# Positions added to x in SBUF by DMAs, ScalarE normalising, and v's products last in a step of the second stage

## The edit

The positions no longer come as patches through TensorE. A plane of positions for all channels is added to x in `plane_a`: for the first 9 rows by VectorE, from a copy loaded on ScalarE's queue; for the rest by adding transfers from DRAM on GpSimd's queue, two for each piece of 8 rows, once its x has landed. Five pieces of x are asked for at the start, each further one when q of an even step has been stored. The bias goes into ScalarE's seed. ScalarE normalises in four operations of 128 x 128, in place of VectorE's one of 128 x 512, and VectorE's reciprocal of even steps comes one tap later. The small loads are issued by GpSimd. In the second stage TensorE makes v after s, and ScalarE copies v first in the next step.

```diff
-    framed = np.zeros((2, H + 2, W + 2), np.float32)
-    framed[:, 1:H + 1, 1:W + 1] = np.stack([rho, theta])
-    shifts = [framed[a, j // 3:j // 3 + H, j % 3:j % 3 + W].reshape(PIX) for a in range(2) for j in range(TAPS)]
-    rows = np.zeros((QUAD, PIX), np.float32)
-    rows[0:2 * TAPS + 1] = np.stack(shifts + [np.ones(PIX, np.float32)])
-
-
-    rows_high = (rows.view(np.uint32) & np.uint32(0xFFFFF000)).view(np.float32)
-    rows_low = rows - rows_high
-    patches = np.concatenate([rows_high, rows_high, rows_low, rows_low], 0)
-    parity = np.stack([k % 2 == 0, k % 2 == 1], 1).astype(np.float32)
-    return {"squares": squares, "head_of": head_of, "head_cols": head_of.T.copy(), "patches": patches,
-            "parity": parity}
+    position = np.tile(np.stack([rho, theta]).reshape(2, PIX), (C // 2, 1)).astype(np.float32)
+    return {"squares": squares, "head_of": head_of, "head_cols": head_of.T.copy(), "position": position}
...
+        position_rows = ring[:, 0:3, :].rearrange("p s n -> p (s n)")[:, 0:(PIECE + 1) * W]
...
+            load_rows(slice(ROWS + 1, PIECE + 1), x_in[0])
             sp.dma_start(squares[:, 0:2, :], squares_d[:, 0:2, :]).then_inc(squares_in, 16)
-            load_rows(slice(ROWS + 1, PIECE + 1), x_in[0])
             load_piece(1)
-            load_piece(2)
             for i, name in enumerate(WEIGHTS):
                 sp.dma_start(nat[:, i, :], w[name]).then_inc(loads, 16)
             sp.dma_start(squares[:, 2:, :], squares_d[:, 2:, :]).then_inc(loads, 16)
-            sp.dma_start(head_of[:, :], head_of_d).then_inc(loads, 16)
-            sp.dma_start(head_cols, head_cols_d).then_inc(loads, 16)
-            for name in VECTORS:
-                if name != "conv_b":
-                    load_vector(name, loads)
-            sp.dma_start(scale8[:, :], w["scale_s"].rearrange("h a b -> h (a b)")).then_inc(loads, 16)
-            sp.dma_start(taps1[:, :], w["W_dw"].rearrange("c o a b -> c (o a b)")).then_inc(loads, 16)
-            for n in range(3, PAIRS):
+            for n in range(2, pieces_ahead):
                 load_piece(n)
...
+                if t % 2 == 0 and t // 2 + pieces_ahead < PAIRS:
+                    load_piece(t // 2 + pieces_ahead)
...
                 pe.wait_ge(loads, 16 * n_setup)
+                pe.wait_ge(small_loads, 16 * n_small)
...
-                pe.wait_ge(patch_chain, 4)
-                moved(pe, patch_in, t)
+                pe.wait_ge(center_tap_set, 1)
                 for k in range(4):
                     o = bank[:, t % 2, k * 128:(k + 1) * 128]
-                    mm(o, rounded(patch(t))[:, k * 128:(k + 1) * 128], ring_r[:, patch_w, 0:128], start=True, stop=False)
                     mm(o, plane_a[:, t * ROWS + k + PE_TAP // 3, PE_TAP % 3:PE_TAP % 3 + W], ring[:, center_tap, 0:128],
-                       start=False, stop=False)
+                       start=True, stop=False)
                     last = mm(o, flat(part(t))[:, k * 128:(k + 1) * 128], square("center"), start=False, stop=True)
                 last.then_inc(centered, 1)
...
-            skewed([(0, read_out), (1, turn_out), (2, project), (3, turn_x1), (4, make_ff1), (5, add_gram), (4, make_v),
-                    (5, make_s)])
+            skewed([(0, read_out), (1, turn_out), (2, project), (3, turn_x1), (4, make_ff1), (5, add_gram), (5, make_s),
+                    (4, make_v)])
...
+            act.dma_start(position_rows[:, 0:(ROWS + 1) * W], position_d[:, 0:(ROWS + 1) * W]).then_inc(position_in, 16)
+            i = VECTORS.index("conv_b")
+            act.dma_start(vectors[:, i:i + 1], w["conv_b"].rearrange("(c o) -> c o", o=1)).then_inc(conv_b_in, 16)
+            act.dma_start(position_rows[:, (ROWS + 1) * W:], position_d[:, (ROWS + 1) * W:(PIECE + 1) * W]).then_inc(more_position_in, 16)
...
-                act.wait_ge(x_in[n], 16)
+                act.wait_ge(placed[n], 32)
                 pair_done(act, conv0, t, 2)
-                op(eight(seeds(n)), tap_rows(n, j), ACT.Copy, scale=taps0[:, j:j + 1]).then_inc(seeded, 1)
+                op(eight(seeds(n)), tap_rows(n, j), ACT.Identity, bias=bias, scale=taps0[:, j:j + 1]).then_inc(seeded, 1)
...
+            def normalize(t):
+
+                done(act, inverted, t)
+                done(act, ctx_added, t, 4)
+                for k in range(4):
+                    last = op(xhat[:, t % 4, k, 0:128], bank[:, t % 2, k * 128:(k + 1) * 128], ACT.Copy,
+                              scale=rstd[:, t % 2, k:k + 1])
+                last.then_inc(normed_t, 1)
...
-            skewed([(9, last_two_at_once(scale_shift)), (7, square_up), (7, keep_weights), (2, make_seed), (9, finish_k),
-                    (9, before(STEPS - 2, finish_q))])
+            skewed([(9, scale_shift), (8, normalize), (7, square_up), (7, keep_weights), (2, make_seed),
+                    (9, finish_k), (9, before(STEPS - 2, finish_q))])
...
-            skewed([(1, copy_out), (3, copy_x1_t), (4, copy_v), (5, before_last(keep_s)), (4, make_gelu), (2, round_x1)])
+            skewed([(5, copy_v), (1, copy_out), (3, copy_x1_t), (5, before_last(keep_s)), (4, make_gelu), (2, round_x1)])
...
+            def place(rows, signal):
+                v.tensor_tensor(inner_a[:, rows, :], inner_a[:, rows, :],
+                                position_rows.rearrange("p (h w) -> p h w", w=W)[:, rows, :], ALU.add).then_inc(signal, 1)
+
+            dve.wait_ge(position_in, 16)
+            dve.wait_ge(x_first, 16)
+            place(slice(0, ROWS + 1), first_placed)
+            dve.wait_ge(more_position_in, 16)
+            dve.wait_ge(x_in[0], 16)
+            place(slice(ROWS + 1, PIECE + 1), rest_placed)
+            dve.wait_ge(squares_in, 16)
+            v.tensor_scalar(ring[:, center_tap, 0:128], square("center"), taps0[:, PE_TAP:PE_TAP + 1], None, ALU.mult
+                            ).then_inc(center_tap_set, 1)
...
-                v.reciprocal(rstd[:, t % 2, :], std[:, t % 2, :]).then_inc(small_chain, 1)
-
-            def normalize(t):
-
-                dve.wait_ge(small_chain, t + 1)
-                done(dve, ctx_added, t, 4)
-                v.tensor_tensor(xhat[:, t % 4, :, 0:128], bank[:, t % 2, :].rearrange("p (k n) -> p k n", n=128),
-                                rstd[:, t % 2, :].unsqueeze(2).broadcast_to([128, 4, 128]), ALU.mult).then_inc(normed_t, 1)
-
-            skewed([(0, taps_before), (3, invert), (0, taps_between), (3, normalize), (0, taps_after), (0, take_weights)])
...
+            skewed([(0, taps_before), (3, odd_only(invert)), (0, taps_between), (3, even_only(invert)), (0, taps_after),
+                    (0, take_weights)])
...
-            def load_patches(t):
-
-                done(pool, centered, t, 4)
-                g.dma_start(rounded(patch(t)), image_rows(patches_d, t)).then_inc(patch_in[t % 4], 16)
-
-            skewed([(0, load_patches)])
+            def add_position(n):
+
+                rows = piece_rows(n)
+                pool.wait_ge(x_in[n], 16)
+                for some in (slice(rows.start, rows.start + ROWS), slice(rows.start + ROWS, rows.stop)):
+                    g.dma_start(inner_a[:, some, :], position_d.rearrange("c (h w) -> c h w", w=W)[:, some, :],
+                                accum_op=ALU.add).then_inc(placed[n], 16)
...
+            for name in VECTORS:
+                if name != "conv_b":
+                    load_vector(name, small_loads)
+            g.dma_start(head_of[:, :], head_of_d).then_inc(small_loads, 16)
+            g.dma_start(head_cols, head_cols_d).then_inc(small_loads, 16)
+            g.dma_start(scale8[:, :], w["scale_s"].rearrange("h a b -> h (a b)")).then_inc(small_loads, 16)
+            g.dma_start(taps1[:, :], w["W_dw"].rearrange("c o a b -> c (o a b)")).then_inc(small_loads, 16)
+            for n in range(1, PAIRS):
+                add_position(n)
```

More of the change, by code:

```diff
@@ L42 @@
 PE_TAP = 4
-QUAD = 32
 LN_EPS = 1e-5
@@ L168, in after, with conv_seq_kernel @@
     return rest
-def conv_seq_kernel(nc, x, w, squares_d, head_of_d, head_cols_d, patches_d, parity_d, out):
+def conv_seq_kernel(nc, x, w, squares_d, head_of_d, head_cols_d, position_d, out):
     ctx = ExitStack()
@@ L191, in conv_seq_kernel @@
         head_cols_t = sb("head_cols", [128, HEADS])
-        parity = sb("parity", [128, 2])
         first_root = sb("first_root", [128, 1])
@@ L251, in blocks @@
             return ring[:, slot, 0:4 * width].rearrange("p (b n) -> p b n", n=width)
-        def patch(t): return 0 + t % 4
         junk = 5
-        patch_w, center_tap = 6, 7
-        spread = mix
+        center_tap = 7
         def seeds(n): return (32, 34)[n % 2]
@@ L381, in conv_seq_kernel @@
         loads = sem("loads")
+        small_loads = sem("small_loads")
         dve_ready = sem("dve_ready")
@@ L395, in conv_seq_kernel @@
         normed = stage("normed")
+        inverted = stage("inverted")
         scaled = stage("scaled")
@@ L452, in conv_seq_kernel @@
         pool_edge = sem("pool_edge")
```

(80 more changed lines are left out.)

## What the kernel has to compute

```python
pf = jnp.tile(jnp.stack([rho, theta]), (Cx // 2, 1, 1))      # even channels rho, odd channels theta
e = conv3x3_depthwise(x + pf, conv_w) + conv_b               # SAME padding
xf = layer_norm(tokens(e)) * ln_g + ln_b                     # tokens: pixels x channels
q, k, v = relu(xf @ Wq), relu(xf @ Wk), xf @ Wv              # 8 heads of 16
x1 = proj((q @ (k.T @ v)) / clip(q . k.sum(), 1e-6)) + proj_b + x
# second layer, on x1
q, k, v = conv1x1(W_qkv, x1)
out_s = proj_s(softmax(q k^T * scale_s) v + conv3x3_depthwise(v))
out_f = proj_f(irfft2(rfft2(x1) * rfft2(ff2(gelu(ff1(x1))))))
out = x1 + out_s * sigmoid(gsf(out_s) + b) + out_f * sigmoid(gfs(out_f) + b)
```

## Where the time went without the edit

| | before |
|---|---|
| measured time, median | 773.17 us |
| profiled execution: its own time, and span of its slowest core | 773.36 us, 771.4 us |
| spans of the eight cores | 766.2 to 771.4 us |
| TensorE, VectorE, ScalarE, GpSimd busy | 688.6, 554.7, 482.0, 244.8 us |
| a step of the first stage, 91 to 207 us | 5.42 us (alternately 5.3 and 5.5) |
| a step of the second stage, 300 to 329 us | 6.1 us |
| the last of the small loads lands | 32 us |
| a load of a piece of x into plane_a, 512 KB | 9.7 us from issue to landing (median of 14) |
| an adding transfer into out, 256 KB | 5.3 us from issue to landing (median of 63) |
| a load of a patch, 256 KB | 3.1 us from issue to landing (median of 32) |

### One profiled run, no edit

How to read it: one execution, slowest core, us unless ns; L and a number is a source line. 1 busy time by engine, 2 the same in 40 slices (tenths; PEclk the granted TensorE clock), 3 DMA queues, 4 the chain that set the end, 5 groups by cost and what they waited for, 6 DMA issues and landing times.

```text
span 771.4 us, 15292 instructions; the slowest of 8 cores (766.2 to 771.4 us)
## 1 busy us (share of the span) xinstructions
PE 688.6 (89%) x4159; PEld 550.2 (71%) x4159; DVE 554.7 (72%) x826; ACT 482.0 (62%) x1069; POOL 244.8 (32%) x355
## 2 busy tenths in 40 slices
PE   0787999999978898988988798999999999999993
PEld 0676888898956787877776698888886555555551
DVE  4868999999236656666564146898898899988952
ACT  2264776676616666656566478888886766666552
POOL 1010010100003434344343144567676133333333
PEclk9999999999979999999999899999999999999997
DMA  6694333332426555555532111111111287877788
GB/s 173 178 257 124 108 89 92 110 98 83 137 69 200 171 179 176 173 171 165 175 127 83 42 55 42 56 56 56 56 57 41 26 111 99 107 101 99 104 107 110
DMA packets 73761, 86.08 MB, mean 112 GB/s; under 512 B 6344, under 2 KB 40912, under 8 KB 73680
## 3 DMA queue, kind: packets, MB, share of 16 engines
q1 hardware_dynamic: 59936, 60.20, 25.4%
q0 software_dynamic: 13744, 24.91, 21.0%
HBM read 43.41 MB, written 41.68 MB: 110 GB/s over the span
## 4 chain that ended last, share of the span: by engine, by line
PE 67%; DVE 12%; issue 9%; ACT 4%; DMA 3%; SPq 3%; DVEq 1%; POOL 0%; ACTq 0%; POOLq 0%
PE bank L813 7%; PE bank L796 4%; PE bank L661 4%; PE bank L803 4%; PE bank L781 4%; PE bank L696 4%; PE bank L683 3%; PE bank L663 3%; PE bank L690 3%; PE bank L835 3%; PE bank L880 3%; PE bank L888 3%; PE bank L855 3%; PE bank L846 3%; PE bank L893 3%
## 5 line engine op out<-in xcount | busy, mean ns | idle before, releaser
L1409 DVE SCALAR_TENSOR_TENSOR ring<-plane_a,taps,ring 128x1024 f32<-128x1024 f32 x112 | 145.2, 1302 | 7.7 <-ACT ring L1057 2.3
L1188 DVE SCALAR_TENSOR_TENSOR ring<-plane_a,taps,ring 128x1024 f32<-128x1024 f32 x105 | 132.7, 1277 | 6.2 <-PE bank L663 3.9
L1482 POOL TENSOR_TENSOR ring_r<-ring,ring_r 128x512 fp32r<-128x512 f32 x31 | 40.0, 1289 | 155.8 <-ACT ring_r L978 155.8
L1389 DVE TENSOR_TENSOR ring<-ring,bank 128x260 f32<-128x260 f32 x128 | 46.0, 418 | 43.9 <-ACT ring L1034 39.7
L1474 POOL DMA_DIRECT2D ring_r<-in_patches x32 | 17.0, 535 | 164.8 <-PE bank L663 164.8
L619 PE MATMUL bank<-ring_r,weights_high 128*128 128x512 f32 x96 | 45.5, 474 | 22.2 <-DVE ring L1282 20.5
L813 PE MATMUL bank<-ring,squares 128*128 128x260 f32 x256 | 63.1, 391 | 0.5 <-DVE ring L1389 0.5
L1531 POOL DMA_DIRECT2D out<-ring x31 | 26.8, 865 | 110.2 <-DVE ring L1448 59.2
L661 PE MATMUL bank<-ring,plane_a 128*128 128x128 f32 x256 | 58.9, 314 | 0.0
L813 PEld LDWEIGHTS bank<-ring,squares 128*128 128x128 f32 x256 | 47.3, 194 | 7.4 <-issue 1.5
L663 PE MATMUL bank<-squares,ring 128*128 128x128 f32 x256 | 52.0, 287 | 0.0
(11 more groups left out here) (170 smaller groups left out, 1833.1 us busy)
## 6 DMA issues: line engine op xcount, KB each, us to landing
out<-ring POOLq DMA_DIRECT2D x63, 256.0 KB, 5.3
ring_r<-in_patches POOLq DMA_DIRECT2D x32, 256.0 KB, 3.1
q_scratch<-ring SPq DMA_DIRECT2D x32, 256.0 KB, 2.1
ring<-q_scratch SPq DMA_DIRECT2D x32, 256.0 KB, 3.2
ring<-in_x SPq DMA_DIRECT2D x32, 256.0 KB, 2.8
out<-ring SPq DMA_DIRECT2D x32, 256.0 KB, 2.0
v_scratch<-ring SPq DMA_DIRECT2D x32, 256.0 KB, 2.3
plane_a<-v_scratch SPq DMA_DIRECT2D x32, 256.0 KB, 3.2
```

What stands on the lines that cost most here:

```text
L1188: v.scalar_tensor_tensor(out=eight(parts(n)), in0=tap_rows(n, own[m]), scalar=taps0[:, own[m]:own[m] + 1], in1=eight(parts(n) if m else se ...
L1389: last = v.tensor_tensor(ring[:, prod(t, i), 0:4 * KW], ring[:, spec_x(xs), 0:4 * KW], bank[:, ss, 0:4 * KW], ALU.mult)
L1409: v.scalar_tensor_tensor(out=eight(convs_v(n)), in0=tap_rows(n, own[m]), scalar=taps1[:, own[m]:own[m] + 1], in1=eight(convs_v(n)), op0=AL ...
L1482: g.tensor_tensor(rounded(x1_low(t)), flat(x1_out(t)), rounded(x1_high(t)).bitcast(F32), ALU.subtract).then_inc(x1_low_done, 1)
```

## Forecast, written ahead of the run

It took TensorE and ScalarE, 4.9 us a step each, to bound the first stage and TensorE's busy 5.4 us the second. Steady steps, faster start and second stage gave 773 - 11 - 7 - 16 = 739 us, range 720 to 762.

## Timing with the edit

New time over old: 1.0349, so slower.

The changed kernel took 3.5% longer than the kernel before: ratio 1.0349, 95% interval 1.0319 to 1.0379; medians over all runs are 810.42 us (795.77 to 820.17, 11 runs) and 772.62 us. Executions in which the cores of one die showed a lower granted clock and took some per cent longer stay out of the ratio, which is why it is lower than the quotient of the medians. The profiled execution took 795.7 us; its slowest core spans 794.0 us, against 771.4 us before.

What follows compares the result with a forecast made beforehand.

Steps and rivals of the forecast that it cites:

- The stage should fill sooner: 7 us: First stage's start: small loads off SyncE's queue, fewer early x requests and a later reciprocal save 7 us of idle time.
- With two engines at 4.9 I expect 5.0 us a step: First stage's steady steps: TensorE and ScalarE at 4.9 us each give 5.0 instead of 5.42, 11 us over 26 steps.
- The strongest way to slower: First stage: x's load and two adding transfers in series make 6.8 us a step, about 787 us; slower given 0.07.
- The chance of 0.07: Whole kernel: the probability given to the changed kernel being slower, beside 0.80 for faster by over 2%.
- TensorE's own busy 5.4 us a step then bounds a step of 6.1: Second stage: with v's products last, TensorE's busy time is the limit; 0.55 us a step over 30 steps, 16 us.

## Looking back

### Why the prediction was wrong

The kernel was forecast 4% faster (739 us) and became 3.5% slower. The first stage was to be 18 us shorter and was 33 us longer, because its sum holds no term for the adding transfers; the second was to be 16 us shorter and was 8. The first stage makes one q in each of its 32 steps, and the q's are used here as its clock.

**The main cause.** The positions are added to x in SBUF by 30 transfers, each of four rows in 512 pieces of 512 bytes (the last has 384), issued by GpSimd, and at 2048 bytes of descriptor room a partition GpSimd could not hold two of them at once: it issued one every 4.9 us, as the earlier one landed, though writing one takes it 1.3 us. The first pieces of x were ready late (5th q at 90.4 us instead of 72.7), and the two transfers in series also made the loop from the q that asks for x to the q that this x lets through 25.1 us long, for four steps. With all 30 transfers left out the first stage ended 42 us sooner and the kernel took 0.977 of the time before (0.972 to 0.982); with nothing but 4096 bytes of room it took 0.993 (0.989 to 0.997), where the change as it stands took 1.035 (1.032 to 1.038) and, measured again, 1.027 (1.024 to 1.030). The room was tried on another chip than these two, and the two differ by 0.8% themselves, but the first stage ended 28.7 us sooner with it, 3.5% of the 809 us on its chip, so trace and ratio agree. On one chip, the room and a longer lead together took 762 us where the change as it stands took 793. That is shown.

The Trainium skill's "DMA: Bandwidth & Descriptors" (section "SWDGE vs HWDGE vs iDMA") says that GpSimd writes the descriptors of its transfers in software into rings kept in a carve-out of SBUF, and that adding during a transfer is possible only on that path. The traces agree as far as the room goes: with 2048 bytes a partition kept for these descriptors the adding transfers started 4.9 us apart, with 4096 back to back. No run here tries to add from another engine's queue.

**"The stage should fill sooner: 7 us."** This is the step that failed first: the start was to gain 7 us, and the new adding transfers stand in its sum at nothing. It counted the small loads that leave SyncE's queue and left out that every pair of steps but the first must now wait for two adding transfers. By the 5th q the start was 17.8 us later. Even with no adding transfers it is only 3.9 us sooner, and with enough room and a longer lead still 3.7 us later, so the 7 us were too many in any case.

**"With two engines at 4.9 I expect 5.0 us a step."** The engines' own limit was right: 5.04 us in each kernel where the transfers don't bind, with ScalarE busy for 27.7 and TensorE for 30 of 30 us. ScalarE's four normalisations cost 1.15 us a step (20.7 us for 18 steps), about as counted (4 x 0.28). But the changed kernel didn't reach that limit between the 5th and the 21st q: 6.28 us instead of 5.42, 13.8 us lost where 7 were to be won over those 16 steps. From the 25th to the 30th q, when all of x was in, its steps were 4.8 us on average.

**The strongest way to slower.** x is asked for three ScalarE steps before it is seeded, and a load and two adding transfers in series, 9.7 + 2 x 5.3 = 20.3 us over three steps, would make 6.8 us a step and about 787 us. It was given as the risk, and it is what happened, in a milder form for each step and with a part that it lacked. The real chain was 16 to 18 us from request to the last landing (a load took 4 to 7 us there and not 9.7), and with the engines' own work behind it the loop took 25.1 us for four steps, 6.28 us each. What it lacked is the late start, which the same serial issue caused. The chance of 0.07 was much too low: all three terms of the loop stood in the profile, they summed to more than the three steps of 15 us that the forecast itself allowed, and nothing in the trace said that two transfers of 512 pieces would overlap. Its 787 us is nearer than it deserves: the loop was 0.5 us a step too slow, the late start was left out, and that the two partly cancel is luck. The time of the request alone doesn't mend it: with all of x asked for at the start, steps fell to 5.04 us, but the first q came 7.4 us later still (63.4 us), for the loads then filled the transfer engines that the adding transfers need.

**"TensorE's own busy 5.4 us a step then bounds a step of 6.1."** For the second stage, with v's products last, 16 us were forecast. Right in direction, half in size. The wait for x1 did go, but a new one took its place: ScalarE's copy of v holds up the next projection, since both use PSUM bank 3 and v now comes last in TensorE's step. With the new order alone in the kernel before, the second stage took 199.6 us against 207.7 (the kernel about 0.99 of its time), and TensorE waited 10.6 us for v's copy in 150 us. The step went from 6.1 to 5.9 us. The mistake was to take one wait away and to read the next limit from an engine's busy time instead of following the chain once more round.

**Not in the sum: the stage's end.** The last two q come 14 us after the 30th instead of 8.6 in every kernel with the change, those without adding transfers too: 5.5 us. TensorE there waits 2.2 us for ScalarE's last normalisation and 1.7 us for its last scaling, and waited for neither before (the same two waits stand in the kernel without adding transfers); the granted clock was 0.72 from 238 to 244 us, where before it was 1.00 at this place. So ScalarE's new order (it normalises, and no longer scales the last two steps together) is the likely reason, but no run undid it.

The first stage's account of the changed kernel: 17.8 us to the 5th q, 13.8 us from there to the 21st, -3.7 us to the 30th, 5.5 us to the last, together 33.3 us (rounded). Less 8.3 us in the second stage and 2.4 us after it, that is the 22.6 us between the two spans. Even with room and a longer lead the stage ended only 1 us sooner than before the change (215.5 against 216.5 us), not 18: what the steps gave back, the late start and the end took.

### What to carry to other kernels

When work moves from an engine to transfers, cost it as a queue: how far apart can they be issued, and how long from request to landing, against the step that consumes them. Count the pieces of each transfer as well as its bytes, for GpSimd's descriptor room fills by pieces (here 2048 bytes a partition took 512 and 384 together, but not twice 512). An idle GpSimd between issues, released by nothing that the profile shows, is the sign to give it more room or larger pieces before anything else. A just-in-time request needs a lead longer than the whole serial latency, but asking for everything at once delays the transfers that the start waits for; with enough descriptor room, 7 pieces ahead beat 5 here by 5.7 us of the stage. And after a wait is taken off a chain, follow the chain again to find the next one.

### What the runs showed of the hardware

- An adding transfer issued by GpSimd, with 512 pieces of 512 bytes, took 1.3 us of its time to write and about 5 us to land. With 2048 bytes a partition a second one was held back until then (starts 4.9 us apart, 9 us where the transfer engines were full); with 4096 bytes two went out back to back. Transfers of 512 and 384 pieces went out back to back with 2048 bytes as well (0.75 us apart), and up to four adding transfers of 256 KB into DRAM, in 2 KB pieces, were under way at once at the end of the kernel before (758 us).
- In the kernel before, GpSimd's patch loads (256 KB as well, in 2 KB pieces) took 0.53 us each to write. The packets of GpSimd's queue went from 13,744 to 25,072 with the change, for about the same bytes (24.91 and 24.34 MB).
- TensorE's idle stretches were paid twice: the granted clock was 0.74 from 20 to 50 us of the changed kernel, and its eight context products (0.89 us at the full clock) took 2.06 us behind waits of 4.3 and 3.7 us, at 67 and 185 us, where the granted clock was 0.50; with the waits gone it was 1.00 from 110 to 140 us.
